# Running the next block's front part inside the current block's four tile slots

### What is the reference?

```python
xn = layernorm(x)
# mixer
u = layernorm(xn, x_norm_w, x_norm_b)
zxbcdt = einsum('bld,od->blo', u, l2norm(in_proj_w)) * DIM ** -0.5
z, xBC, dt_raw = split(zxbcdt)                 # 512, 640, 4 columns
xBC = silu(conv4(xBC) + conv_b)                # causal, per channel
x, B, C = split(xBC)                           # 4 heads x 128, 64, 64
dt = softplus(dt_raw + dt_bias)
cum = cumsum(dt * A)                           # within a chunk
decay = where(lower_triangle, exp(cum_i - cum_j), 0)
y_intra = (C @ B.T * decay * dt_j) @ x
y_inter = exp(cum) * (C @ state)
state = state * exp(cum_end) + (B * dt * exp(cum_end - cum)).T @ x
g = (y + D * x) * silu(z)
mix = rmsnorm(g) @ l2norm(out_proj_w).T
# feed-forward, fq = blockwise FP4 quantize and dequantize, blocks of 16
h = silu(fq(xn) @ fq(w_gate).T) * (fq(xn) @ fq(w_up).T)
ffn = fq(h) @ fq(w_down).T
out = x + mix + ffn
```

### What was edited?

Each engine's order of work is written anew. The front part of the next block is spread over the four tile slots of the current one: the u transposes, the step sizes and two x projections in slot 1, two more x projections and the running sums in slot 2, the last x projection, the first tile's feed-forward products, the log decays and the first tile's scan inputs in slot 3. The z projections open a block. The convolved x and the step sizes get two buffers. The decays are formed another way: TensorE sums the step terms of all four tiles with a triangular matrix, and each tile's log decay is a selection of those sums plus a mask of -1e30, less a per-partition bias that ScalarE subtracts inside the exponential; GpSimd's masked operands fall away, and ScalarE's exponential is cut into four of 128 columns. The score's mask product on VectorE becomes a plain copy on ScalarE. The bank order follows the new order.

Below are the new helpers and the new order of each engine; the old bodies stand in the kernel above, and other lines are left out.

```diff
+        sum_hi = sb("sum_hi", [SUMS, HEADS * P], F32R)
+        sums = sb("sums", [SUMS, HEADS, P], F32R)
+        less_sum = sb("less_sum", [P, HEADS, TILES])
...
+        xcs = sb("xcs", [P, 2, XT, BLOCK])
+        xc = [xcs[:, 0], xcs[:, 1]]
+        xd = sb("xd", [P, ZT, BLOCK])
+        c2 = arena[:, part + part // 2:2 * part].rearrange("p (o i) -> p o i", o=2)
...
+            def running_sums(at):
+                b = bank.of("sums")
+                pe.wait_ge(*da_done.at(at))
+                pe.wait_ge(*bank.emptied(at, "sums"))
+                for m in range(HEADS):
+                    mm = nc.tensor.matmul(banks[b][0:SUMS, m * P:(m + 1) * P], da[:, m], upto[:, :], start=True, stop=True)
+                mm.then_inc(bank.filled_sem[b], 1)
+                b = bank.of("back")
+                pe.wait_ge(*bank.emptied(at, "back"))
+                nc.tensor.matmul(banks[b][:, 0:HEADS * TILES], upto[:, :], da[:, :, 0:TILES], start=True,
+                                 stop=True).then_inc(bank.filled_sem[b], 1)
+            def log_decays(at):
+                pe.wait_ge(*sum_hi_done.at(at))
+                pe.wait_ge(*sum_lo_done.at(at))
+                for t in range(TILES):
+                    b = bank.of("seg", t)
+                    pe.wait_ge(*bank.emptied(at, "seg", t))
+                    nc.tensor.matmul(banks[b][:, :], tile_row[:, t], sums[:, :, :].rearrange("k h i -> k (h i)"),
+                                     start=True, stop=False)
+                    nc.tensor.matmul(banks[b][:, :], ident_r[:, :], never_r[:, :].unsqueeze(1).broadcast_to((P, HEADS, P)),
+                                     start=False, stop=True).then_inc(bank.filled_sem[b], 1)
+                    b = bank.of("cum", t)
+                    pe.wait_ge(*bank.emptied(at, "cum", t))
+                    for odd in range(2):
+                        mm = nc.tensor.matmul(banks[b][:, 0:PAIRS * P], own_cols[:, t, odd], sums[:, odd::2],
+                                              start=(odd == 0), stop=(odd == 1))
+                    mm.then_inc(bank.filled_sem[b], 1)
...
+                nxt, other = at.plus(1), (h + 1) % 2
                 for m in range(ZT):
+                    in_proj(at, "z", m, m * P)
+                ffn_up(at, 1)
+                scan_in(at, h, 1)
+                scan_out(at, h, 0)
+                h_turn(at, 0)
+                ffn_up(at, 2)
+                scan_in(at, h, 2)
+                scan_out(at, h, 1)
+                if more:
+                    turn(nxt, "u", u2n, u2n_done)
+                output(at, 0)
+                if more:
+                    steps(nxt)
+                    x_proj(nxt, 1)
+                h_turn(at, 1)
+                ffn_up(at, 3)
+                scan_in(at, h, 3)
+                scan_out(at, h, 2)
+                if more:
+                    x_proj(nxt, 2)
+                output(at, 1)
+                if more:
+                    running_sums(nxt)
+                    turn(nxt, "q", xn, xq_done)
+                h_turn(at, 2)
+                if more:
+                    x_proj(nxt, 3)
+                scan_out(at, h, 3)
+                output(at, 2)
+                if more:
+                    ffn_up(nxt, 0)
+                h_turn(at, 3)
+                if more:
+                    log_decays(nxt)
+                    scan_in(nxt, other, 0)
+                output(at, TILES - 1)
...
+            def sums_high(at):
+                b = bank.of("sums")
+                act.wait_ge(*bank.filled(at, "sums"))
+                act.wait_ge(*sum_lo_done.at(at.plus(-1)))
+                act.wait_ge(*carry_done.at(at.plus(-1)))
+                act.sem_inc(waited, 1)
+                act.activation(sum_hi[LOW:, :], banks[b][LOW:SUMS, :], ACT.Copy).then_inc(sum_hi_done.sem, 1)
+                act.activation(sums[0:TILES].rearrange("k h i -> k (h i)"), banks[b][0:TILES, :],
+                               ACT.Copy).then_inc(sum_hi_done.sem, 1)
+            def decays(at):
+                act.wait_ge(*less_sum_done.at(at))
+                act.wait_ge(*att_done.at(at.plus(-1)))
+                act.wait_ge(*bw_done.at(at.plus(-1)))
+                act.wait_ge(*ce_done.at(at.plus(-1)))
+                act.wait_ge(*kept_done.at(at.plus(-1)))
+                    for m in range(HEADS):
+                        ins = act.activation(decay[:, t, m], banks[b][:, m * P:(m + 1) * P], ACT.Exp, bias=less_sum[:, m, t:t + 1])
+                    ins.then_inc(decay_done.sem, 1)
+            def score_out(at, t):
+                b = bank.of("score", t)
+                act.wait_ge(*bank.filled(at, "score", t))
+                act.wait_ge(*att_done.at(*two_before(at, t)))
+                act.activation(scm[:, t % 2], banks[b][:, P:2 * P], ACT.Copy).then_inc(scm_done.sem, 1)
...
+                z_gates(at)
+                skips(at, h)
+                gates(at, 1)
+                score_out(at, 1)
+                h_turned(at, 0)
+                h_round(at, 1)
+                if more:
+                    act.wait_ge(*bank.filled(at, "u", KT - 1))
+                    norm_again(nxt)
+                gates(at, 2)
+                square(at, 0)
+                score_out(at, 2)
+                h_round(at, 2)
+                if more:
+                    turned(nxt, "u", u2t[0], u2t_hi_done, bank.filled(at, "z", ZT - 1))
+                    x_round(nxt)
+                    halo(nxt, other)
+                    softplus(nxt)
+                    convolved(nxt, other, 1)
+                h_turned(at, 1)
+                gates(at, 3)
+                square(at, 1)
+                score_out(at, 3)
+                h_round(at, 3)
+                if more:
+                    convolved(nxt, other, 2)
+                    sums_high(nxt)
+                    turned(nxt, "q", xqt[0], xqt_hi_done, bank.filled(at, "up", TILES - 1, 1))
+                h_turned(at, 2)
+                if more:
+                    silu_x(nxt, other, (0, 1))
+                    convolved(nxt, other, 3)
+                square(at, 2)
+                if more:
+                    silu_x(nxt, other, (2, 3))
+                    silu_x(nxt, other, (4,))
+                    gates(nxt, 0)
+                square(at, 3)
+                h_turned(at, 3)
+                if more:
+                    decays(nxt)
+                    score_out(nxt, 0)
+                    h_round(nxt, 0)
...
-            def log_decays(at, tiles=range(TILES)):
-                for t in tiles:
-                    if t == 0:
-                        pool.wait_ge(*da_lo_done.at(at))
-                        pool.wait_ge(*bank.filled(at.plus(-1), "cum", TILES - 1))
-                    for dst, src in zip(da_upto, (da_hi, da_lo)):
-                        ins = pool.tensor_tensor(dst[:, t], upto[:, :].unsqueeze(1).broadcast_to((P, HEADS, P)),
-                                                 src[:, t].bitcast(F32).unsqueeze(2).broadcast_to((P, HEADS, P)), ALU.mult)
-                    ins.then_inc(da_upto_done.sem, 1)
...
+                attend(at, 0)
+                keep(at, h, 0)
+                h_times_scale(at, 0)
+                h_over_scale(at, 1)
+                attend(at, 1)
+                if more:
+                    root(nxt)
+                gated(at, 0)
+                keep(at, h, 1)
+                h_times_scale(at, 1)
+                if more:
+                    second_root(nxt)
+                add_squares(at, 0)
+                h_over_scale(at, 2)
+                attend(at, 2)
+                if more:
+                    x_over_scale(nxt)
+                gated(at, 1)
+                keep(at, h, 2)
+                rms_root(at, 0)
+                h_times_scale(at, 2)
+                add_squares(at, 1)
+                h_over_scale(at, 3)
+                attend(at, 3)
+                if more:
+                    x_times_scale(nxt)
+                gated(at, 2)
+                keep(at, h, 3)
+                rms_root(at, 1)
+                h_times_scale(at, 3)
+                add_squares(at, 2)
+                gated(at, 3)
+                rms_root(at, 2)
+                if more:
+                    h_over_scale(nxt, 0)
+                add_squares(at, 3)
+                rms_root(at, 3)
 
...
+            def sums_low(at):
+                b = bank.of("sums")
+                dve.wait_ge(*sum_hi_done.at(at))
+                dve.tensor_tensor(sums[LOW:].rearrange("k h i -> k (h i)"), banks[b][LOW:SUMS, :], sum_hi[LOW:, :].bitcast(F32),
+                                  ALU.subtract).then_inc(sum_lo_done.sem, 1)
+                b = bank.of("back")
+                dve.wait_ge(*bank.filled(at, "back"))
+                dve.wait_ge(*decay_done.at(at.plus(-1)))
+                dve.tensor_scalar(less_sum[:, :, :].rearrange("p h t -> p (h t)"), banks[b][:, 0:HEADS * TILES], -1.0, None,
+                                  ALU.mult).then_inc(less_sum_done.sem, 1)
...
```

(113 more changed lines are left out.)

780 lines of the change are left out of this document (339 added, 441 removed).

### Where does the old version spend its time?

How to read it: one execution, slowest core, us unless ns; L and a number is a source line. 1 busy time by engine, 2 the same in 40 slices (tenths; PEclk the granted TensorE clock), 3 DMA queues, 4 the chain that set the end, 5 groups by cost and what they waited for, 6 DMA issues and landing times.

```text
span 2662.1 us, 41967 instructions
## 1 busy us (share of the span) xinstructions
PE 2394.5 (90%) x13122; PEld 2048.4 (77%) x13122; DVE 2164.3 (81%) x3873; ACT 1222.4 (46%) x2356; POOL 1794.9 (67%) x1538
## 2 busy tenths in 40 slices
PE   0799999999999999999999999999999999999999
PEld 0688787877777778787777778778887778878777
DVE  7878888778888787878778978788888878887886
ACT  0544454544455544455444455434445444445443
POOL 1278666677766677666677766677666776766785
PEclk9999999999999999999999999999999999999999
DMA  2000000000000000000000000000000000000000
GB/s 82 5 21 1 20 20 20 20 18 3 20 20 20 20 16 4 20 20 20 20 8 12 20 20 20 20 8 12 20 20 20 20 4 16 20 20 20 20 1 21
DMA packets 44241, 47.27 MB, mean 18 GB/s; under 512 B 3820, under 2 KB 39408, under 8 KB 44144
## 3 DMA queue, kind: packets, MB, share of 16 engines
q1 hardware_dynamic: 42104, 45.82, 5.7%
q10 hardware_dynamic: 2040, 0.54, 0.1%
HBM read 21.19 MB, written 16.78 MB: 14 GB/s over the span
## 4 chain that ended last, share of the span: by engine, by line
DVE 37%; PE 35%; issue 18%; POOL 7%; DMA 1%; DVEq 1%; SPq 0%; ACT 0%; POOLq 0%; ACTq 0%
PE bank L654 10%; PE bank L535 6%; DVE both L1227 4%; DVE xv L1060 4%; DVE hv L1257 4%; DVE xv L1076 3%; DVE hs L1246 3%; DVE hv L1243 3%; PE bank L545 2%; PE bank L663 2%; POOL att L981 2%; POOL ce L986 2%; DVE u_in L1355 2%; POOL xv L903 2%; PE bank L587 1%
## 5 line engine op out<-in xcount | busy, mean ns | idle before, releaser
L1227 DVE SCALAR_TENSOR_TENSOR both<-xraw,cw,both 128x512 f32<-128x512 f32 x480 | 424.7, 956 | 40.8 <-issue 38.3
L654 PE MATMUL bank<-wdown_t,ht 128*128 128x256 f32 (+1 forms) x1536 | 381.8, 390 | 59.2 <-DVE u_in L1358 36.6
L654 PEld LDWEIGHTS bank<-wdown_t,ht 128*128 128x128 f32 (+1 forms) x1536 | 276.4, 189 | 153.2 <-issue 92.2
L545 PE MATMUL bank<-wgu_hi,xqt_hi 128*128 128x352 f32 x1024 | 344.0, 336 | 0.0
L545 PE MATMUL bank<-wgu_lo,xqt_hi 128*128 128x352 f32 x1024 | 334.1, 326 | 0.0
L545 PE MATMUL bank<-wgu_hi,xqt_lo 128*128 128x352 f32 x1024 | 333.9, 326 | 0.0
L786 ACT ACTIVATE he<-hv 128x704 bf16<-128x704 f32 x128 | 100.8, 787 | 439.3 <-POOL hv L941 439.3
L941 POOL TENSOR_TENSOR hv<-hv,hrs 128x704 f32<-128x704 f32 x128 | 177.7, 1388 | 165.0 <-DVE hrs L1253 161.2
L890 POOL TENSOR_TENSOR rstd<-ve,minus_half 128x4 f32<-128x4 f32 x32 | 32.5, 1015 | 351.9 <-DVE ve L1048 351.9
L852 ACT ACTIVATE ht<-bank 128x512 f32<-128x512 f32 (+2 forms) x384 | 116.4, 380 | 302.6 <-PE bank L644 302.6
L663 PE MATMUL bank<-wout_t,g 128*128 128x256 f32 x1024 | 252.6, 389 | 0.0
(11 more groups left out here) (182 smaller groups left out, 6312.7 us busy)
## 6 DMA issues: line engine op xcount, KB each, us to landing
u_in<-in_L_attn_u SPq DMA_DIRECT2D x32, 512.0 KB, 3.5
out<-u_in SPq DMA_DIRECT2D x32, 512.0 KB, 2.9
c<-both SPq DMA_DIRECT2D x64, 128.0 KB, 2.3
arena<-in_L_attn_in_proj_w SPq DMA_DIRECT2D x1, 1152.0 KB
hv<-in_L_ffn_w_down SPq DMA_DIRECT2D x1, 704.0 KB
arena<-in_L_ffn_w_gate SPq DMA_DIRECT2D x1, 640.0 KB
arena<-in_L_ffn_w_up SPq DMA_DIRECT2D x1, 640.0 KB
g<-in_L_attn_out_proj_w SPq DMA_DIRECT2D x1, 512.0 KB
```

The costliest lines, as they stand in the source:

```text
L545: mm = nc.tensor.matmul(banks[b][:, 0:FH], x[:, k, t * P:(t + 1) * P], wt[:, k, c0:c0 + FH], start=(n == 0), stop=(n == 3 * KT - 1))
L654: nc.tensor.matmul(banks[b][:, DIM:2 * DIM], ht[0:w, t % 2, k, :], wdown_t[0:w, k, :], start=(k == 0), stop=(k == FT - 1))
L1227: dve.scalar_tensor_tensor(out=xc[:, m, :], in0=xraw[:, m, j:j + BLOCK], scalar=cw[:, m, j:j + 1], in1=xc[:, m, :], op0=ALU.mult, op1=ALU. ...
```

### How long did it take before?

| what | value |
|---|---|
| median of 3 runs | 2661.09 us (2659.88 to 2664.22) |
| the profiled execution's own time | 2663.89 us |
| its span | 2662.1 us |
| TensorE matmul, busy | 2394.5 us (90%) |
| VectorE, busy | 2164.3 us (81%) |
| GpSimd, busy | 1794.9 us (67%) |
| ScalarE, busy | 1222.4 us (46%) |

### What was expected?

TensorE was taken to set the pace, with about 75 us of work per block as a floor. Cutting its 5.5 us idle per block to 2 to 3 saves 32 x 3.3 = 106 us, giving 2555 us, range 2490 to 2640.

### What happened to the run time?

New time over old: 1.1253, so slower.

The changed kernel takes 2995.22 us (median of 4 runs, 2992.41 to 2998.12), the kernel before, in the same comparison, 2661.62 us (4 runs, 2659.88 to 2664.22). The ratio is 1.1253, with a 95% interval of 1.1233 to 1.1272: 334 us slower. The profiled execution took 2992.41 us, its span is 2990.7 us.

What follows compares the result with a forecast made beforehand.

Steps and rivals of the forecast that it cites:

- I leave 2 to 3 us of idle per block: TensorE idle expected to remain in each block after the change, out of about 5.5 us before it.
- a saving of 3.3 us: Time each block was to save through less TensorE idle; 32 x 3.3 = 106 us in all.
- the 5.5 us of TensorE idle per block: TensorE's idle before the change, laid to the order at a block's end; 175 us at most to gain.
- 75 us per block is a floor: TensorE's work per block, hardly reduced: two of four 256-column matmuls per tile go, four small ones and one more come.
- Six taps, an input grid and an output overload a slot: VectorE's slot 2, also with a tile's grid: over 20 us against TensorE's 18; tile 3's scan then waits for banks.
- The named way to a slower kernel: ScalarE's softplus waits for VectorE, delaying convolution copies and the turned hidden tile: 2 us per block, 2725 us; slower overall 0.13.
- GpSimd loses 9.8 us a block: Two GpSimd products per tile, 1250 and 1194 ns, fall away; GpSimd was not held to be the bound.

### Why was the prediction wrong?

It said 2555 us, 106 us faster. The kernel got 334 us slower. The main cause is the new order of work: TensorE, which sets the pace, now stands three times a block behind work that ScalarE and VectorE take too late, and runs at half clock behind most of these waits. The new decays in the old order alone took 2696.27 us, 34 us above the kernel before; so about 300 us came with the order (and a score mask moved to ScalarE and second buffers) or with how it and the decays act together. Moving just one chain of it, tile 1's gates and the next block's norms, to the block's start took the changed kernel from 2995.22 to 2822.27 us with the arithmetic untouched: 173 us back.

- **"I leave 2 to 3 us of idle per block", a saving of 3.3 us: failed, and it is the step that turned the sign.** The prediction took the 5.5 us of TensorE idle per block as what a better spread would shrink, and checked that each engine's total fits. The totals did fit: VectorE is busy about 65 us of a 90.5 us block, as before. But an instruction's place in its queue counts, not the total. The three main waits sum to 129.7 + 107.6 + 40.0 = 277.3 us, about 9 us a block. ScalarE held tile 1's gates behind z gates and skips (VectorE idle for 8.08 us), which made the next block's norms, their scaled copy and tile 2's gates late: 3.91 us of TensorE's idle time. VectorE held a 0.16 us mean square behind 4.42 us of taps: 3.73 us. The Trainium skill (PSUM — Partial Sum Buffer, Engine vs sequencer instructions) states that the queues of ScalarE, VectorE and GpSimd are strictly first in, first out; this trace agrees, with the gates at 1133.70 us right behind skips whose result VectorE first used at 1140.86.
- **The clock was not in the sum: failed, and the largest single term.** The mean granted clock fell from 0.984 to 0.932 of 2.4 GHz. By (1 - clock) x span, an estimate, that costs 203 us where it cost 43: 160 of the 329 us that the span grew, with 108 for longer waits and 61 for the rest. The clock record has 408 us at half clock, and some 350 of them begin at one of the three waits or within 2.5 us behind it; 41 begin in the log decays or right behind them. In the block read closely, stretches of 3.5 to 4.5 us follow the three waits at a mean clock of 0.51 to 0.62, the second of them only after 1.8 us of narrow matmuls at 0.99, and one of 3.6 us at 0.53 follows the log decays. The new decays in the old order have 140 us of half clock behind the log decays, and none behind the waits of about 1 us. The kernel before had 1 us waits without a fall, and a wait of 1.85 us followed by half clock in some blocks but not in all. The Trainium skill (TensorE: Matmul & The Clock Gate, What's actually happening) describes the 1.2 GHz state as the default that activity releases; the trace agrees with the two states, in 512-column matmuls that start every 0.43 us against 0.23.
- **TensorE removes little work, so 75 us per block is a floor: too low by about 2 us.** The prediction counted matmuls, and not what each takes. The running sums take 1.24 us, and a tile's log decays 1.08 us in place of 0.92, at full clock, as the mask's 512 columns take 0.43 us where a 512-column decay matmul took 0.23. That is about 1.9 us a block, or 60 us in all; the new decays in the old order show a remainder 70 us larger.
- **Six taps, an input grid and an output overload a slot, and waits for banks follow: right in kind, the size far too small.** It was the taps ahead of a mean square that held a bank, and 3.73 us for it alone is more than the 2 to 3 us left for all.
- **The named way to a slower kernel, ScalarE's softplus waiting between activations of another table: seen, but not the main part.** VectorE does wait 4.40 us for tile 3's gates, which ScalarE takes behind the softplus and the convolution's copies, and there are four table loads a block where there were two. Yet the price, 2 us a block or 2725 us, left out both the clock and the chain at the block's start. The larger part of ScalarE's extra work was not tested by itself; with the exponential not cut in four, and the subtraction left out, 62 of the 198 us that it gained went, and the kernel took 2989.36 us.
- **GpSimd loses 9.8 us a block, but isn't the bound: right in size.** Its busy time fell by 298 us, 9.3 us a block, and in the changed kernel no time saved shows for it. It is not worthless, though: with the new decays in the old order TensorE's waits fell from 181 to 115 us.

What stays open. Local repairs did not bring the time back. With the mean square put ahead of the taps as the only edit the kernel took 3159.98 us: SiLUs then waited 5.40 us for the later taps and held tile 2's square behind them, and TensorE waited 5.5 us for that square. With the early gates and norms as well it took 2909.24 us. With the square ahead of the SiLUs as a third repair it took 2841.43 us, and two further moves on top, tile 2's output earlier and the log decays behind the last output, took 2864.74 and 2897.77. Each left or made another wait of TensorE. With the three repairs TensorE waited less than before the change (139 against 181 us) and lost 181 us more to the clock; 324 of its 452 us at half clock begin in the log decays, behind a wait of 2.1 us. Whether any order with these log decays keeps the clock up was not shown (in the old order it falls behind them in 24 of 32 blocks), nor was the new order run with the old decays.

### What carries over to other kernels?

When work is spread over slots, follow for each bank the instruction that empties it, and ask what stands ahead of it in its engine's queue and what that waits for; totals that fit say nothing of it. Where TensorE sets the pace, price a wait with what the clock shows after it: here 108 us of longer waits came with 160 us lost to the clock. And move one chain at a time with a profile after each, as a repair that takes away one wait can make another that is longer.

### What did the runs show of the hardware that was not expected?

**Half clock without a wait.** The log decays, matmuls with a 36-row contraction and a mask, ran back to back at a granted clock of 1.00, and the work behind them at 0.53 (1208.9 to 1212.5 us of the changed kernel). It is so in 9 of the changed kernel's 32 blocks. The same arithmetic in the old order showed the same, 1.00 and then 0.56, in 24 of 32 blocks, with no wait of TensorE there. The three-wait story doesn't cover this; what in the series lowers the clock was not isolated.

**VectorE slowed by GpSimd.** Three operations on 128x4 elements follow each other on VectorE; the one that reads two tensors while GpSimd multiplies took 1.37 us, its neighbours in GpSimd's gaps 0.15 and 0.17 us. A fourth, which reads one tensor, took 1.11 us beside another of GpSimd's operations. VectorE's order:

```profile
1139.83 1.11 DVE L1215 TENSOR_SCALAR ve<-mv 128x4 f32<-128x4 f32 x1
...
1145.17 0.15 DVE L1219 TENSOR_TENSOR ve<-mv,rstd 128x4 f32<-128x4 f32 x1
1145.36 1.37 DVE L1221 TENSOR_TENSOR ve<-ve,rstd 128x4 f32<-128x4 f32 x1
1146.77 0.17 DVE L1223 TENSOR_SCALAR ve<-ve 128x4 f32<-128x4 f32 x1
```

and GpSimd's at the same time:

```profile
1139.62 1.29 POOL L1129 TENSOR_TENSOR ce<-arena 128x512 f32<-128x512 f32 x1
...
1145.33 1.38 POOL L1099 TENSOR_TENSOR hv<-hv,hs 128x704 f32<-128x704 f32 x1 [0.83 <-DVE hv L1432]
1147.02 1.24 POOL L1058 TENSOR_TENSOR rstd<-ve,minus_half 128x4 f32<-128x4 f32 x1 [0.30 <-DVE ve L1223]
```

The slow two-tensor operation ends within 0.02 us of GpSimd's multiplication, and this line has a median of 1.375 us over all 32 blocks; the one-tensor line ends within 0.03 us of GpSimd's operation here and has a median of 1.10 us. The Trainium skill (GPSIMD Engine Reference, Specifications) says that GpSimd shares its SBUF interfaces with VectorE, with contention for VectorE instructions in a two-port performance mode or with two SBUF inputs; the trace agrees for two inputs, with 1.37 against 0.15 us, and doesn't show in which mode the one-tensor operation ran. The taps, which read two tensors, fit this: 966 ns in the mean in the kernel before, 835 in the changed one (1000 to 1364 us), and 747 (1000 to 1324 us) with the new decays in the old order, where little else changed than that GpSimd's masked operands fell away.
